# Image statistics aggregated by quarters, and VectorE's operations of a step in another order

### What is the reference?

```python
g = x.reshape(B, 32, 4, H, W)
gn = (g - mean(g, (2, 3, 4))) / sqrt(var(g, (2, 3, 4)) + 1e-5)
Q, K, V = conv1x1(gn, wq), conv1x1(gn, wk), conv1x1(gn, wv)        # 128 -> 64 channels
attn = softmax(einsum('nqc,nkc->nqk', Qw, Kw) * 64 ** -0.5)        # in each 7x7 window
y = conv1x1(einsum('nqk,nkc->nqc', attn, Vw), wo)                  # 64 -> 128 channels
out = x + y * inv + (bn_beta - bn_mean * inv)                      # inv = bn_gamma / sqrt(bn_var + 1e-5)
```

### What does the change do?

The moments are taken in quarters: after each group's 8 strips one bn_aggr over 32 records of 6 values, copied into one of four slots; at the last group the mean over the four slots, and the spread of the four means about the group's mean, replace the one bn_aggr over 128 records. The quarter's bn_aggr stands in step 0 of each group, behind the subtraction. The order of VectorE's step goes from maximum, stats, subtraction, stats, residual, sum, residual, reciprocal to maximum, subtraction, stats, residual, sum, reciprocal, residual, stats. The small operations at the image's end are woven in two at a time instead of one, and the loop over groups ahead of the first image is unrolled.

```diff
@@ -101,7 +101,10 @@
         smax = sb("smax", [P, PAIRS])
         ssum = sb("ssum", [P, PAIRS])
         rinv = [sb(f"rinv{j}", [P, PAIRS]) for j in range(2)]
-        stats = sb("stats", [P, NS, CHUNKS, 6])
+        stats = sb("stats", [P, STRIPS, CHUNKS, 6])
+        part_moments = sb("part_moments", [P, 2])
+        parts = sb("parts", [P, TG, 2])
+        part_off = sb("part_off", [P, TG])
         gn = sb("gn", [P, 2])
         gn_next = sb("gn_next", [P, 2])
         moments = sb("moments", [P, BLK])
@@ -177,6 +180,8 @@
         o_copied = sem("o_copied")
         y_done = sem("y_done")
         y_added = sem("y_added")
+        part_done = sem("part_done")
+        part_kept = sem("part_kept")
         dve_step = sem("dve_step")
 
         block = ctx.enter_context(nc.Block())
@@ -353,31 +358,42 @@
                 yield from chain(nc.vector.tensor_scalar(bmean[:, :].rearrange("p (a b) -> p a b", b=GN_GROUP),
                                                          bsum[:, :].unsqueeze(2).to_broadcast(
                                                              [P, BLK // GN_GROUP, GN_GROUP]),
-                                                         1.0 / GN_GROUP, None, ALU.mult), base)
+                                                         1.0 / (GN_GROUP * TG), None, ALU.mult), base)
                 yield from chain(nc.vector.transpose(dst[:, :], bmean[:, :]), base)
 
-            def take_stats(g, j, strip, chunks):
+            def take_stats(g, j, chunks):
 
                 for c in chunks:
                     slot = j % STAT_RING
                     if c == 0:
                         dve.wait_ge(st_loaded[slot], 16 * (2 * (g - 1) + j // STAT_RING + 1))
-                    ins = nc.vector.bn_stats(stats[:, strip, c, :], st[slot][:, c * QCOL:(c + 1) * QCOL])
+                    ins = nc.vector.bn_stats(stats[:, j, c, :], st[slot][:, c * QCOL:(c + 1) * QCOL])
                     if c == CHUNKS - 1:
                         ins.then_inc(st_used[slot], 1)
 
+            def strips_have_stats(g):
+                for j in range(STAT_RING):
+                    dve.wait_ge(st_used[j], 2 * g)
+
+            def take_part(n, part):
+
+                nc.vector.bn_aggr(part_moments[:, :],
+                                  stats[:, :, :, :].rearrange("p s c v -> p (s c v)")).then_inc(part_done, 1)
+                dve.wait_ge(part_done, n + 1)
+                nc.vector.tensor_copy(parts[:, part, :], part_moments[:, :]).then_inc(part_kept, 1)
+
             def group_statistics(b, base):
 
-
-                for j in range(STAT_RING):
-                    dve.wait_ge(st_used[j], 2 * (TG * (b + 1) - 1))
                 nc.vector.memset(spread[:, :], 0.0)
-
-                link(nc.vector.bn_aggr(moments[:, 0:2], stats[:, :, :, :].rearrange("p s c v -> p (s c v)")), base)
+                dve.wait_ge(part_kept, TG * (b + 1))
+                yield from chain(nc.vector.tensor_reduce(moments[:, 0:2], parts[:, :, :].rearrange("p t v -> p v t"),
+                                                         AX.X, ALU.add), base)
                 yield from group_mean(gmoments, moments, base)
-                yield from chain(nc.vector.tensor_tensor(newton[:, :], moments[:, 0:1], gmoments[:, 0:1],
+                yield from chain(nc.vector.tensor_scalar(part_off[:, :], parts[:, :, 0], gmoments[:, 0:1], None,
                                                          ALU.subtract), base)
-                yield from chain(nc.vector.tensor_tensor(spread[:, 0:1], newton[:, :], newton[:, :], ALU.mult), base)
+                yield from chain(nc.vector.tensor_tensor(part_off[:, :], part_off[:, :], part_off[:, :], ALU.mult),
+                                 base)
+                yield from chain(nc.vector.tensor_reduce(spread[:, 0:1], part_off[:, :], AX.X, ALU.add), base)
                 yield from group_mean(gspread, spread, base)
                 yield from chain(nc.vector.scalar_tensor_tensor(gvar[:, :], gmoments[:, 1:2], GN_EPS, gspread[:, 0:1],
                                                                 ALU.add, ALU.add), base)
@@ -427,18 +443,16 @@
                 nc.vector.scalar_tensor_tensor(po, y_ps[h][:, 0:QCOL].rearrange("p (i c) -> p i c", i=WIN),
                                                bias[:, :], px, ALU.add, ALU.add).then_inc(y_added, 1)
 
-            def step(g, k, last=False, stat=None, between=iter(())):
+            def step(g, k, last=False, stat=None, between=iter(()), part=None):
                 if there(k + SCORE_LEAD, last):
                     maximum(g, k + SCORE_LEAD)
-                    next(between, None)
-                if stat is not None:
-                    take_stats(*stat[:3], stat[3])
-                    next(between, None)
                 if there(k + SCORE_LEAD, last):
                     below_maximum(g, k + SCORE_LEAD)
-                    next(between, None)
+                if part is not None:
+                    take_part(*part)
+                next(between, None)
                 if stat is not None:
-                    take_stats(*stat[:3], stat[4])
+                    take_stats(*stat[:2], stat[2])
                     next(between, None)
                 if there(k + OUTPUT_LEAD, last):
                     residual(g, k + OUTPUT_LEAD, 0)
@@ -446,13 +460,17 @@
                 if there(k + SCORE_LEAD, last):
                     total(g, k + SCORE_LEAD)
                     next(between, None)
+                if there(k + SCORE_LEAD, last):
+                    inverse(g, k + SCORE_LEAD)
+                    next(between, None)
                 if there(k + OUTPUT_LEAD, last):
                     residual(g, k + OUTPUT_LEAD, 1)
                     next(between, None)
-                if there(k + SCORE_LEAD, last):
-                    inverse(g, k + SCORE_LEAD)
-
-            def body(g, strip, last=False, between=None, late=None):
+                if stat is not None:
+                    take_stats(*stat[:2], stat[3])
+                    next(between, None)
+
+            def body(g, part, more=True, last=False, between=None, late=None):
 
 
 
@@ -462,7 +480,10 @@
                     if chains.get(k) is not None:
                         between = chains[k]
                     j, c = k // 2, 2 * (k % 2)
-                    step(g, k, last, None if strip is None else (g + TG + 1, j, strip + j, [c], [c + 1]), between)
+                    if k == 0 and part is not None:
+                        strips_have_stats(g + TG)
+                    step(g, k, last, (g + TG + 1, j, [c], [c + 1]) if more else None, between,
+                         (g + TG, part) if k == 0 and part is not None else None)
 
             link(nc.vector.memset(moments[:, :], 0.0))
             link(nc.vector.memset(powers[:, :], 1.0))
@@ -526,9 +547,12 @@
             dve.wait_ge(w_split, 3)
             nc.vector.memset(sc_ps[:, :, :], 0.0).then_inc(sc_cleared, 1)
 
-            with dve.Fori(1, TG) as g:
+            take_part(0, 0)
+            for g in range(1, TG):
                 for j in range(STRIPS):
-                    take_stats(g, j, g * STRIPS + j, range(CHUNKS))
+                    take_stats(g, j, range(CHUNKS))
+                strips_have_stats(g)
+                take_part(g, g)
             links = -steps[0]
             for _ in group_statistics(0, 0):
                 pass
@@ -537,15 +561,20 @@
                 pass
 
             for j in range(FILL_STRIPS):
-                take_stats(TG, j, j, range(CHUNKS))
+                take_stats(TG, j, range(CHUNKS))
             for k in range(-XN_LEAD, 0):
                 j = k + XN_LEAD + FILL_STRIPS
-                step(0, k, stat=(TG, j, j, [0, 1], [2, 3]) if j < STRIPS else None)
+                step(0, k, stat=(TG, j, [0, 1], [2, 3]) if j < STRIPS else None)
             prologue = steps[0]
 
             per_image = links + 2
 
-            def last_group(b, strip):
+            def by_twos(links):
+                for n, _ in enumerate(links):
+                    if n % 2:
+                        yield
+
+            def last_group(b, more):
 
 
                 steps[0] = prologue
@@ -562,18 +591,18 @@
                     dve.wait_ge(xn_ready, OCTETS * TG * (b + 1))
                     yield from scale_shift(gn, gn_ready, base)
 
-                body(TG * b + TG - 1, strip, between=early(), late=late())
+                body(TG * b + TG - 1, TG - 1, more, between=by_twos(early()), late=late())
 
             with dve.Fori(0, B - 2) as b:
                 with dve.Fori(0, TG - 1) as t:
-                    body(TG * b + t, (t + 1) * STRIPS)
-                last_group(b, 0)
+                    body(TG * b + t, t)
+                last_group(b, True)
             with dve.Fori(0, TG - 1) as t:
-                body(TG * (B - 2) + t, (t + 1) * STRIPS)
-            last_group(B - 2, None)
+                body(TG * (B - 2) + t, t)
+            last_group(B - 2, False)
```

(4 more changed lines are left out.)

### What does the profiler show before the change?

How to read it: one execution, slowest core, us unless ns; L and a number is a source line. 1 busy time by engine, 2 the same in 40 slices (tenths; PEclk the granted TensorE clock), 3 DMA queues, 4 the chain that set the end, 5 groups by cost and what they waited for, 6 DMA issues and landing times.

```text
span 2340.3 us, 172213 instructions
## 1 busy us (share of the span) xinstructions
PE 2192.8 (94%) x73735; PEld 1744.1 (75%) x73735; DVE 1977.9 (85%) x4342; ACT 1886.7 (81%) x3077; POOL 1661.7 (71%) x1546
## 2 busy tenths in 40 slices
PE   0399999999999999999999999999999999999998
PEld 0278777777778777777877887778877788777886
DVE  8878898888988889888898888888888888877666
ACT  0388878888788887788878888888878888788886
POOL 1367777777677776677767777777767777777775
PEclk9999999999999999999999999999999999999999
DMA  9657777677677776677767777677777777455552
GB/s 346 263 210 285 284 267 278 260 288 288 254 282 275 284 285 260 257 289 288 284 252 282 285 283 286 260 262 285 283 268 278 270 284 285 179 193 192 192 191 111
DMA packets 110782, 611.30 MB, mean 261 GB/s; under 512 B 13088, under 2 KB 13408, under 8 KB 110688
## 3 DMA queue, kind: packets, MB, share of 16 engines
q1 hardware_dynamic: 110688, 610.42, 69.7%
HBM read 404.85 MB, written 205.52 MB: 261 GB/s over the span
## 4 chain that ended last, share of the span: by engine, by line
PE 84%; issue 8%; POOL 4%; DVE 3%; ACT 1%; SPq 0%; DVEq 0%; POOLq 0%; ACTq 0%; DMA 0%
PE qk_ps L679 23%; PE v_ps L679 15%; PE y_ps L765 13%; PE pt_ps L687 12%; PE qk_ps L749 11%; PE sc_ps L731 10%; POOL xl L279 2%; DVE moments L376 1%; POOL xh L285 1%; POOL pnorm L292 0%; DVE stats L474 0%; ACT qk L597 0%; ACT prob L601 0%; DVE os L427 0%; ACT ot L624 0%
## 5 line engine op out<-in xcount | busy, mean ns | idle before, releaser
L292 POOL TENSOR_TENSOR pnorm<-prob,rinv 128x392 f32<-128x392 f32 x512 | 432.2, 844 | 588.7 <-DVE rinv L416 588.7
L279 POOL TENSOR_TENSOR xl<-xn,xh 128x784 f16<-128x784 f32 x512 | 835.8, 1632 | 0.6
L427 DVE SCALAR_TENSOR_TENSOR os<-y_ps,bias,xs 128x392 f32<-128x392 f32 x1024 | 628.5, 614 | 12.4 <-PE y_ps L765 9.7
L365 DVE BATCH_NORM_STATS2 stats<-st 128x392 f32 (+1 forms) x992 | 543.5, 557 | 4.0 <-DMA st<-x_dram 3.7
L588 ACT ACTIVATE xn<-xs,gn 128x784 f32<-128x784 f32 x428 | 466.6, 1091 | 63.1 <-issue 63.1
L624 ACT ACTIVATE ot<-qk_ps 128x392 f32<-128x392 f32 x512 | 271.0, 529 | 289.9 <-PE qk_ps L749 289.9
L285 POOL CAST xh<-xn 128x784 f16<-128x784 f32 x512 | 438.9, 857 | 78.8 <-ACT xn L588 78.8
L397 DVE TENSOR_REDUCE smax<-sc_ps 128x8 f32<-128x392 f32 x512 | 289.1, 565 | 207.6 <-PE sc_ps L731 193.8
L765 PE MATMUL y_ps<-ot,woT 64*64 64x196 f32 x8192 | 461.6, 334 | 2.6 <-DVE os L427 1.8
L597 ACT ACTIVATE qk<-qk_ps 128x784 f32<-128x784 f32 x512 | 421.5, 823 | 34.1 <-PE qk_ps L679 19.2
L679 PE MATMUL v_ps<-w_hi,xl 128*64 128x64 f16 x8192 | 444.2, 196 | 0.0
(11 more groups left out here) (78 smaller groups left out, 3150.2 us busy)
## 6 DMA issues: line engine op xcount, KB each, us to landing
xs<-x_dram SPq DMA_DIRECT2D x256, 784.0 KB, 5.4
out_dram<-os SPq DMA_DIRECT2D x256, 784.0 KB, 3.7
st<-x_dram SPq DMA_DIRECT2D x248, 784.0 KB, 6.7
id_sb<-ident_dram SPq DMA_DIRECT2D x1, 64.0 KB, 4.0
wo_sb<-wo_dram SPq DMA_DIRECT2D x2, 32.0 KB, 3.5
wq_sb<-wq_dram SPq DMA_DIRECT2D x1, 32.0 KB, 5.4
wk_sb<-wk_dram SPq DMA_DIRECT2D x1, 32.0 KB, 5.0
wv_sb<-wv_dram SPq DMA_DIRECT2D x1, 32.0 KB, 4.5
```

What stands on the lines that cost most here:

```text
L279: nc.gpsimd.tensor_tensor(slots(xl[j], w), windows(xn[j], w), slots(xh[j], w), ALU.subtract).then_inc(xl_ready, 1)
L292: nc.gpsimd.tensor_tensor(pnorm[n % 2][:, :, 0:TOK], prob[n % 2][:, :, :], rinv[n % 2][:, :].unsqueeze(2).to_broadcast([P, PAIRS, TOK]), A ...
L365: ins = nc.vector.bn_stats(stats[:, strip, c, :], st[slot][:, c * QCOL:(c + 1) * QCOL])
L427: nc.vector.scalar_tensor_tensor(po, y_ps[h][:, 0:QCOL].rearrange("p (i c) -> p i c", i=WIN), bias[:, :], px, ALU.add, ALU.add).then_inc(y ...
```

### What were the times without the change?

| what | before |
|---|---|
| median of 3 runs | 2342.38 us (2341.56 to 2343.14) |
| the profiled execution's own time | 2342.14 us |
| its span in the trace | 2340.3 us |
| PE busy (matmuls) | 2192.8 us, 94% of the span |
| DVE busy | 1977.9 us, 85% |
| ACT busy | 1886.7 us, 81% |
| POOL busy | 1661.7 us, 71% |
| DMA, hardware queue | 69.7% of 16 engines |
| granted PE clock, mean | 0.989 |

### Faster or slower?

About level: a run takes 0.21% more time than it did.

| what | before | changed |
|---|---|---|
| median (17 runs each) | 2341.48 us (2338.36 to 2344.15) | 2346.03 us (2343.01 to 2349.85) |
| ratio, 95% interval | | 1.0021 [1.0014, 1.0029] |
| the profiled execution's own time | 2342.14 us | 2343.01 us |
| its span | 2340.3 us | 2341.2 us |

The changed kernel is slower by about 0.2%, 4.5 to 5 us. The two profiled executions lie only 0.9 us apart: the one of after is the fastest of its 17. So the spans are not to be compared as wholes; the traces have to be compared piece by piece.

What follows compares the result with a forecast made beforehand. TensorE was taken to bound ordinary steps (busy 68.00 of 68 us), with the image's end on the path. 2342.4 - 10 (image ends) - 2 (start) + 3 (other quarters) gave about 2333 us, 2321 to 2343 in 8 of 10 cases.

Steps and rivals of the forecast that it cites:

- some 1 us of slack: up to 0.15 us each, 3 us in all: Other quarters, one step of a group: about 1.15 us added against some 1 us slack, costing 3 us in all.
- the bank's margin of 0.5 us: Ordinary step: second residual ends near 1163.4, TensorE overwrites its bank at 1164.09, leaving about 0.5 us of slack.
- 1.5 us gained each, 10 us in all: Seven image boundaries: each loses 3.7 us instead of 5.2, so 1.5 us gained, 10 us over seven.
- The wait for late scores: Image's end: aggregation holds VectorE 3.58 us before the subtraction; TensorE's next scores start after 1.79 us of idleness.
- The forecast's own terms: Image's end: 4 us extra work in two steps, 0.9 us idle time to fill, 3.7 us lost at each boundary.
- The loss before: Image's end before the change: four steps take 22.02 us where 16.8 are due, 5.2 us at each of seven boundaries.
- Ordinary steps stay at 4.2 us: Ordinary steps: TensorE bounds them and the later second residual keeps about 0.5 us of slack, so 4.2 us remains.
- The strongest way to slower: Late second residual makes TensorE wait 0.03 us or more for its bank in each of 512 steps; near 2350 us.
- The shorter last aggregation: Ahead of the first image: last aggregation shorter by 2.6 us, about 2 us net gain.

### Why was the prediction wrong?

The forecast was 2333 us, faster by 0.4%; measured was 2346.03 against 2341.48 us, slower by 0.2% [1.0014, 1.0029].

**The main cause.** An image is four groups of 16 steps of 4.2 us; the sums below are of step starts in the traces. Each quarter's aggregation stands ahead of VectorE's second residual, and TensorE waits for the PSUM bank that this residual frees: a step with a quarter takes 5.06 us instead of 4.20. That happens in 14 groups (the second and third of seven images) and costs 12.0 us in the trace. The gain at the seven image ends is only 6.1 us (513.2 to 507.1 us for the last groups). With the 21 quarters outside the last groups left out the kernel took 2342.0 us, ratio 0.9997 [0.9987, 1.0006]: the slowdown is gone. (In that trace the 14 groups were 12.0 us shorter, and the first and last groups, with more steps at a lower clock, 8.6 us longer.) Leaving out a 0.47 us operation in front of the residuals shortened the step by 0.24 us, leaving out an equal one behind them by nothing, so it is what stands ahead of the second residual that counts, not VectorE's load.

**The step that failed: "some 1 us of slack: up to 0.15 us each, 3 us in all" for the quarters.** Each costs 0.86 us in the second and third groups, and 14 times 0.86 is 12.0 us, not 3. Both terms of the difference were off, the insert more than the slack. The insert was put at 1.15 us and delays the residual by 1.64: 1.28 for the aggregation with its copy, 0.26 because the maximum starts later behind a wait for the strips' statistics, which the forecast put at nothing, and 0.10 because the subtraction follows the maximum later. The slack of 1 us is what VectorE's idle time before the change (0.17 and 0.35 us a step) and the bank's margin of 0.5 us add up to. In the changed trace VectorE has its idle time in one place, ahead of the sum, and makes up 0.46 us there. The second residual then starts 1.19 us late. The margin of the bank is 0.49 us, as forecast, but only 0.34 of it is absorbed; 0.85 us is paid.

The number of times was overstated: the first groups pay little. In their six steps with a quarter the excess was 0.3 to 0.7 us four times and nothing twice, under 2 us together.

**The image's end: 1.5 us gained each, 10 us in all; it was 6.1 in all, and little of it by the way forecast.** The wait for late scores went, as forecast. But TensorE then waits for the bank, 2.27 and 1.03 us at the end looked at, and the loss left is 5.3 us (72.8 against 67.5) and not 3.7. The forecast's own terms do not give 3.7 either: 4 us of extra work less 0.9 us of idle time is 3.1. The loss before was read from one image end, the fourth image's, with 5.2 us. That one took 72.6 us with the clock at 1.00 throughout, and 72.8 after the change: where the forecast was read nothing was gained. Of the 6.1 us, 3.7 come from five ends at which the kernel before took 73.5 us with a step at a granted clock of 0.70; whether the change keeps the clock up there or luck did is not shown. The seventh end gave 2.5 us.

**The pairs.** With the small operations one at a time, as before the change, at six of the image ends the last groups took 496.4 instead of 507.1 us and the kernel 2337.85 us, ratio 0.9974 [0.9965, 0.9983]. So with quarters and with the new order the change would have been a gain, and the pairs took it away. The clock does not explain this, as 72.8 us also stands where it stayed at 1.00. Nor do waits of VectorE's small operations for GpSimd, of which there is more one by one. The squaring of the quarters' deviations then took 1.19 us at one image end, ending at 1466.26, as a subtraction of GpSimd did (1464.62 to 1466.25). The second row is the same operation in pairs, 0.15 us:

```profile
1465.07 1.19 DVE L394 TENSOR_TENSOR part_off<-part_off 128x4 f32<-128x4 f32 x1
```

```profile
1465.55 0.15 DVE L394 TENSOR_TENSOR part_off<-part_off 128x4 f32<-128x4 f32 x1
```

The operation that adds the two variances goes the other way, 0.95 us in pairs and 0.46 one by one. The rows of it (count, then ns least, median, most), first with pairs:

```profile
L398 DVE SCALAR_TENSOR_TENSOR gvar<-gmoments,gspread x8: 153/948/949, 82.6 to 2028.9; 128x1 f32<-128x1 f32 x8
```

and one by one:

```profile
L398 DVE SCALAR_TENSOR_TENSOR gvar<-gmoments,gspread x8: 151/464/468, 84.1 to 2025.7; 128x1 f32<-128x1 f32 x8
```

**Ordinary steps stay at 4.2 us: right.** The strongest way to slower, TensorE waiting for the bank in each of 512 steps, did not come: the second and third groups without a quarter took 67.50 us in either order. A slowdown beyond 0.2% had a chance of 0.10 in the forecast. It was the right wait in the wrong steps, those with a quarter.

**The order itself.** With the old order put back, except that in a step with a quarter the subtraction stayed ahead of the aggregation and both bn_stats behind it, quarters and pairs kept, the kernel took 2359.22 us, ratio 1.0063, and a step with a quarter cost 1.25 us instead of 0.86. In that step the quarter's copy fell under a cast of GpSimd and took 0.50 us longer. What the subtraction ahead of the aggregation is worth by itself no run shows.

**The start.** The shorter last aggregation was to give 2 us. The changed kernel's trace reaches step 16 1.9 us earlier, but this piece was between 167.1 and 172.6 us in the profiles of kernels that differ little there, so this is not shown either way.

**What stays open.** The sums of the columns are +12.0 and -6.1 us and the medians differ by 4.5 us; that the remainder of -1.4 us is the start and the first groups is argued, not shown. The first groups are 4.1 us shorter in the changed kernel's trace, which has a step at a lower clock in two of six where the trace before has one in five; whether that is the change's doing is open. Why a kernel shows a lower clock in a first or last group in one image and not in the next was not settled; it moved single profiles by several us, and took back 5 us or more in two kernels with less work to do.

### What carries over to other kernels?

Where one engine bounds a periodic step and another has idle time, an insert is free only up to the margin of the wait that comes next behind it, read in the order as it will be, not up to the engine's idle share. To the insert belong the waits that it brings with it. A boundary that comes several times is priced from all its repeats, with the granted clock beside each, not from one. Cutting a long operation into pieces does not help where each piece still goes beyond that margin: here, with the new order and the pairs in both kernels, the pieces cost 12.0 us in two of the three other groups and made the last groups 10.8 us shorter than one aggregation at the image's end did. Small dependent operations woven into the steps did better here spread thinly: 71.0 us for an image's last group one at a time, 72.8 two at a time.

### What did the runs show of the hardware?

An instruction of VectorE can stand still until an instruction of GpSimd ends. A copy of two elements per partition took 0.67 us in the kernel with the old order and ended with the cast that ran beside it (1622.24 and 1622.22), against 0.17 us when no GpSimd operation ran; in the changed kernel the 128x1 addition of two SBUF operands started at 1467.67 under GpSimd's subtraction and ended at 1468.62, as that did:

```profile
1466.98 1.63 POOL L284 TENSOR_TENSOR xl<-xn,xh 128x784 f16<-128x784 f32 x1
```

The Trainium skill, "SBUF — State Buffer", section "Who interferes with whom", says that a VectorE instruction in a two-port mode, or with two SBUF inputs beside a GpSimd operation that reads SBUF, shares a locked port pair with it, and that the later one blocks in full. The addition has two SBUF inputs, and the trace agrees: it started after GpSimd's subtraction and ended with it. The copy's row agrees with the first kind, but in which mode it ran no row shows.

Bn_aggr goes by its elements: 1.01 us for 192, 3.58 us for 768 per partition. Cutting it in four costs four times 1.01, with a wait and a copy 1.27 each, so the sum grew from 3.58 to 5.1 us.

A dip of TensorE's clock behind a stall goes with 1.5 us more for a step. Two steps of first groups, from the trace before and the trace after, each right behind a stall of the same kind:

```profile
414.05:419.73 5.68, 4.60 (x78) 3.36 (x80) 3.81 (x8) 3.81 (x6) 1.47 (x2) 0.70 0.97 354
```

```profile
413.10:417.30 4.20, 3.13 (x78) 2.35 (x80) 2.71 (x6) 3.62 (x6) 1.05 (x2) 1.00 1.01 358
```

The granted clock, 0.70 and 1.00 as means over the step, lies between or at the two levels of 1.2 and 2.4 GHz, and the stalls ahead of the two steps are alike (7.0 us steps in both). Within the changed kernel alone this step took 4.20 us at 1.00 in four of six first groups, and 5.33 and 5.78 us at 0.76 and 0.70 in the other two. The Trainium skill, "TensorE: Matmul & The Clock Gate", section "What's actually happening", has the clock at half or at full rate by how busy the engine has been; the rows agree with the levels, and do not show why one image dips and another does not.
